# Layer 0 attention: softmax sums by four column tiles of TensorE, and inverses taken in packed form

**Trace summary.** How to read it: one execution, slowest core, us unless ns; L and a number is a source line. 1 busy time by engine, 2 the same in 40 slices (tenths; PEclk the granted TensorE clock), 3 DMA queues, 4 the chain that set the end, 5 groups by cost and what they waited for, 6 DMA issues and landing times. The chain is left out here.

```text
span 2280.6 us, 30505 instructions
## 1 busy us (share of the span) xinstructions
PE 1798.1 (79%) x9076; PEld 887.0 (39%) x9090; DVE 1653.5 (73%) x3703; ACT 987.9 (43%) x1947; POOL 762.7 (33%) x659
## 2 busy tenths in 40 slices
PE   4799999996556997669979947996756888739996
PEld 2344444443342335213344422335412233437775
DVE  3576777775556883489944867863568999779998
ACT  1334444442423663239841013761255766335552
POOL 2455555552130221300010131221015666434443
PEclk8899999997777997779998977996867998759998
DMA  4343443330004110331100032100010000020000
GB/s 126 92 94 88 97 93 89 92 79 12 17 9 142 44 37 2 115 94 38 37 3 0 0 114 75 46 23 5 17 40 17 0 0 0 11 83 1 0 0 19
DMA packets 98010, 105.64 MB, mean 46 GB/s; under 512 B 27650, under 2 KB 72196, under 8 KB 97252
## 3 DMA queue, kind: packets, MB, share of 16 engines
q1 hardware_dynamic: 97892, 104.18, 16.9%
HBM read 36.49 MB, written 19.92 MB: 25 GB/s over the span
## 5 line engine op out<-in xcount | busy, mean ns | idle before, releaser
L2214 ACT ACTIVATE l0a_core_probs<-bank 128x512 f32<-128x512 f32 x256 | 151.9, 598 | 185.0 <-PE bank L2128 177.5
L538 PE MATMUL bank<-stg_k_st,stg_q_st 48*128 48x512 bf16 (+3 forms) x768 | 172.0, 349 | 51.4 <-PEq L266 46.4
L2037 DVE TENSOR_REDUCE l0a_core_rowmax<-bank 128x1 f32<-128x512 f32 x256 | 169.3, 667 | 47.0 <-PE bank L2015 46.5
L1503 POOL TENSOR_TENSOR l3scan_hc<-l3scan_state,l3scan_c_sb 128x512 f32<-128x512 f32 x128 | 162.1, 1269 | 82.3 <-DVE l3scan_state L1485 73.0
L554 PE MATMUL bank<-stg_q_st,stg_k_st 64*128 64x512 bf16 (+3 forms) x768 | 165.6, 334 | 24.5 <-ACT l1a_core_probs L610 8.2
L1443 PE MATMUL bank<-l3scan_hc,ident 128*128 128x512 f32 x256 | 153.2, 689 | 30.1 <-DVE l3m_zs L1495 21.0
L591 DVE TENSOR_REDUCE l1f_core_rowmax<-bank 128x1 f32<-128x512 f32 x256 | 154.3, 671 | 10.0 <-PE bank L538 10.0
L2015 PE MATMUL bank<-l0a_core_k_hi,l0a_core_q_split 128*128 128x512 f32 x256 | 127.7, 508 | 42.2 <-DMA l0a_core_q_split<-l0a_core_q_rest 29.8
L610 ACT ACTIVATE l1f_core_probs<-bank 128x512 f32<-128x512 f32 x256 | 138.0, 602 | 44.3 <-PE bank L554 41.0
L1485 DVE TENSOR_TENSOR_SCAN l3scan_state<-l3scan_decay,bank 128x512 f32<-128x512 f32 x128 | 154.1, 1209 | 1.5 <-ACT l3scan_decay L1465 1.5
L1765 POOL TENSOR_TENSOR l3e_hid_lo<-l3e_hid,l3e_hid_hi 128x512 fp32r<-128x512 f32 x72 | 100.8, 1401 | 136.4 <-DVE l3e_hid_hi L1756 136.4
(11 more groups left out here) (495 smaller groups left out, 4078.1 us busy)
## 6 DMA issues: line engine op xcount, KB each, us to landing
l0a_core_q_t<-l0a_core_q_t SPq DMA_DIRECT2D x128, 64.0 KB, 2.0
l0a_core_q_split<-l0a_core_q_hi SPq DMA_DIRECT2D x64, 128.0 KB, 2.3
l0a_core_q_max<-l0a_core_q_hi SPq DMA_DIRECT2D x64, 128.0 KB, 2.3
l0a_core_q_split<-l0a_core_q_rest SPq DMA_DIRECT2D x64, 128.0 KB, 2.3
l3g_w<-in_l3f_w SPq DMA_DIRECT2D x18, 256.0 KB, 5.9
l0a_core_k_t<-l0a_core_k_t SPq DMA_DIRECT2D x64, 64.0 KB, 2.0
l0a_core_k_lo<-l0a_core_k_rest SPq DMA_DIRECT2D x32, 128.0 KB, 2.3
stg_q_st<-l1a_q_scr SPq DMA_DIRECT2D x32, 96.0 KB, 2.5
```

The costliest lines, as they stand in the source:

```text
L538: nc.tensor.matmul(bank_of["m", n][:, 0:keys_to(qt)], q_st[g][half(r), j, qt * P:(qt + 1) * P], k_st[g][half(r), j, 0:keys_to(qt)], start= ...
L1503: nc.gpsimd.tensor_tensor(hc[n % HC_RING][:, :], state[n % RING][:, :], c_sb[n % RING][:, :], ALU.mult).then_inc(hc_done, 1)
L2037: ins = nc.vector.tensor_reduce(rowmax[p % 2][:, s:s + 1], src[:, :], AX.X, ALU.max)
L2214: nc.scalar.activation(probs[p % 2][:, kt, h, :], e_bank[(p + s + (s >= SUM_AT)) % 2][:, :], ACT.Exp, scale=scale).then_inc(exp_done, 1)
```

**Old kernel.**

| what | value |
|---|---|
| median of 3 runs | 2286.45 us |
| the profiled execution: its time, its span | 2282.32 us, 2280.6 us |
| PE busy, 100 to 200 us, clock 1.00 | 94.31 us of 100 |
| DVE, ACT, POOL busy, 100 to 200 us | 71.80, 40.77, 56.21 us |
| transposes of the maxima of two units that follow each other start at | 255.88 and 270.64 us |
| last product of the sums starts, last multiplication by inverses starts | 540.90 us, 546.0 us |
| placing a part of q: size, median from issue to landing | 128 KB, 2.3 us |

**Computes.**

```python
q = (x @ Wq).reshape(B, L, 16, 64)
k = (x @ Wk).reshape(B, L, 4, 64)
v = (x @ Wv).reshape(B, L, 4, 64)
q = q * cos + _rotate_half(q) * sin
k = k * cos + _rotate_half(k) * sin
qg = q.reshape(B, L, 4, 4, 64)
attn = softmax(einsum('bqkgd,bskd->bkgqs', qg, k) * 64 ** -0.5, axis=-1)
out = einsum('bkgqs,bskd->bqkgd', attn, v).reshape(B, L, 1024) @ Wo
```

**Change tried.** TensorE sums all four key tiles of both heads itself. It uses four column tiles of 32 output rows: rows 0 to 31 get head 0 of key tiles 0 and 2, rows 32 to 63 head 0 of key tiles 1 and 3, and the other two the same for head 1. GpSimd's additions are gone. ScalarE copies the bank to `sums`. SyncE gathers one row of each column tile into `packed` (128 partitions with 4 tokens each), VectorE adds the two rows of a head and takes the reciprocals of 8 elements per partition, SyncE stores them to DRAM and spreads them over 64 partitions for each head. The output's multiplication moves from step 0 to step 2 of its unit, the product with Wo from step 3 to step 4.

```diff
+SUM_TILE = 32
+SUM_ROWS = P // SUM_TILE
...
-            total = [sc.sb(f"total{i}", [P, 2, SEQ]) for i in range(2)]
+            sums = [sc.sb(f"sums{i}", [P, SEQ]) for i in range(2)]
+            packed = [sc.sb(f"packed{i}", [P, SUM_ROWS, TPS]) for i in range(2)]
+            packed_inv = [sc.sb(f"packed_inv{i}", [P, 2, TPS]) for i in range(2)]
             inv = [sc.sb(f"inv{i}", [P, SEQ]) for i in range(2)]
+            inv_scr = [sc.scratch(f"inv_scr{i}", [2, SEQ], F32) for i in range(2)]
-            ones = sc.sb("ones", [P, A_DH])
+            ones = sc.sb("ones", [P, SUM_TILE])
...
             def pe_sum(pe, unit, later=SUM_AT - 1):
 
                 b, p = at(*unit, 1)
-                wait_unit(pe, summed, unit, 1, 1)
                 pe.wait_ge(exp_done, A_STEPS * (number(unit) + 1) + later)
-                for h in range(2):
-                    nc.tensor.matmul(e_bank[(p + SUM_AT) % 2][half[h], :], ones[:, :], total[unit[1] % 2][:, h, :], start=True, stop=False)
-                for h in range(2):
-                    mm = nc.tensor.matmul(e_bank[(p + SUM_AT) % 2][half[h], :], ones[:, :], probs[unit[1] % 2][:, TPS - 1, h, :], start=False, stop=True)
+                for i in range(TPS // 2):
+                    for j in range(SUM_ROWS):
+                        mm = nc.tensor.matmul(e_bank[(p + SUM_AT) % 2][SUM_TILE * j:SUM_TILE * (j + 1), :], ones[:, :],
+                                              probs[unit[1] % 2][:, 2 * i + j % 2, j // 2, :], start=i == 0, stop=i == TPS // 2 - 1)
                 mm.then_inc(s_ready, 1)
 
...
             def pe_unit(pe, b, p):
                 for s in range(A_STEPS):
                     pe_e(pe, b, p, s)
-                    if s == SUM_AT and is_real(at(b, p, -2)):
+                    if s == SUM_AT + 1 and is_real(at(b, p, -2)):
                         pe_y(pe, at(b, p, -2))
                     if s == SUM_AT - 1 and is_real(at(b, p, -1)):
...
-            def dve_invert(dve, unit, i):
-                cols, piece = slice(i * SEQ // PIECES, (i + 1) * SEQ // PIECES), inv[unit[1] % 2]
-                dve.wait_ge(s_kept, number(unit) + 1)
-                nc.vector.reciprocal(piece[:, cols], piece[:, cols]).then_inc(inverted, 1)
+            def slot_rounds(unit):
+
+                return PAIRS // 2 * unit[0] + unit[1] // 2 + 1
+
+            def dve_invert(dve, unit):
+                i = unit[1] % 2
+                dve.wait_ge(sums_packed[i], 16 * SUM_ROWS * slot_rounds(unit))
+                nc.vector.tensor_tensor(packed_inv[i][:, :, :], packed[i][:, 0:SUM_ROWS:2, :], packed[i][:, 1:SUM_ROWS:2, :], ALU.add).then_inc(added, 1)
+                dve.wait_ge(added, number(unit) + 1)
+                nc.vector.reciprocal(packed_inv[i][:, :, :], packed_inv[i][:, :, :]).then_inc(inverted, 1)
 
             def dve_norm(dve, unit):
                 b, p = unit
-                dve.wait_ge(inverted, PIECES * (number(unit) + 1))
+                dve.wait_ge(inv_spread[p % 2], 32 * slot_rounds(unit))
                 wait_unit(dve, y_step, at(b, p, -2), 1, 1)
                 dve.wait_ge(pv_done, TPS * (number(unit) + 1))
                 nc.vector.tensor_tensor(o_n[p % 2][:, :], o_bank[p % 2][:, :], inv[p % 2][:, :], ALU.mult).then_inc(normed, 1)
...
             def dve_unit(dve, b, p):
                 last, listed = at(b, p, -1), numbered(b, p)
                 for s in range(A_STEPS):
+                    if s == 2 and is_real(at(b, p, -2)):
+                        dve_norm(dve, at(b, p, -2))
                     for n, use in listed:
                         if step_of(use) == s:
                             dve_use(dve, n, use)
-
-                    if 3 <= s < 3 + PIECES and is_real(last):
-                        dve_invert(dve, last, s - 3)
-                    if s == 0 and is_real(at(b, p, -2)):
-                        dve_norm(dve, at(b, p, -2))
+                    if s == 5 and is_real(last):
+                        dve_invert(dve, last)
...
                 rope = at(b, p, 3)
                 for s in range(A_STEPS):
                     kt, h = divmod(s, 2)
-                    if h == 0:
-                        wait_unit(act, pv_done, at(b, p, -2), TPS, kt + 1)
-                    if s == 2 * (TPS - 1):
+                    if s == 0:
                         wait_unit(act, s_ready, at(b, p, -2), 1, 1)
-                    if s == 0:
-                        wait_unit(act, summed, at(b, p, -2), 1, 1)
                     act.wait_ge(e_ready, A_STEPS * (PAIRS * b + p) + s + 1)
                     nc.scalar.activation(probs[p % 2][:, kt, h, :], e_bank[(p + s + (s >= SUM_AT)) % 2][:, :], ACT.Exp, scale=scale).then_inc(exp_done, 1)
...
             def act_sum(act, unit):
                 p = unit[1]
                 act.wait_ge(s_ready, number(unit) + 1)
-                wait_unit(act, normed, at(*unit, -2), 1, 1)
-                nc.scalar.copy(inv[p % 2][:, :], e_bank[(p + 1 + SUM_AT) % 2][:, :]).then_inc(s_kept, 1)
+                if is_real(at(*unit, -2)):
+                    act.wait_ge(sums_packed[p % 2], 16 * SUM_ROWS * slot_rounds(at(*unit, -2)))
+                nc.scalar.copy(sums[p % 2][:, :], e_bank[(p + 1 + SUM_AT) % 2][:, :]).then_inc(s_kept, 1)
...
                 if is_real(rope):
                     for what in "qk" if keyed(rope) else "q":
                         pool_rope(pool, rope, numbered(b, p), what)
-                wait_unit(pool, s_ready, at(b, p, -2), 1, 1)
-                pool_total(pool, (b, p), 1)
                 if is_real(rope):
                     pool_q_low(pool, rope)
                     if keyed(rope):
                         pool_k_low(pool, rope)
-                pool_total(pool, (b, p), 2)
-
-            def pool_total(pool, unit, kt):
-                u, i = number(unit), unit[1] % 2
-                pool.wait_ge(exp_done, A_STEPS * u + 2 * (kt + 1))
-                if kt > 1:
-                    pool.wait_ge(pool_step, u + kt - 1)
-                add = nc.gpsimd.tensor_tensor(total[i][:, :, :], total[i][:, :, :] if kt > 1 else probs[i][:, 0, :, :], probs[i][:, kt, :, :], ALU.add)
-                add.then_inc(summed if kt == TPS - 2 else pool_step, 1)
...
+            def sp_pack(sp, unit):
+                i = unit[1] % 2
+                sp.wait_ge(s_kept, number(unit) + 1)
+                for j in range(SUM_ROWS):
+                    sp.dma_start(packed[i][:, j, :], sums[i][SUM_TILE * j:SUM_TILE * j + 1, :].rearrange("o (c t) -> o c t", t=TPS)).then_inc(
+                        sums_packed[i], 16)
+
+            def sp_store(sp, unit):
+                i = unit[1] % 2
+                sp.wait_ge(inverted, number(unit) + 1)
+                sp.dma_start(inv_scr[i].rearrange("h (c t) -> c h t", t=TPS), packed_inv[i][:, :, :]).then_inc(inv_stored[i], 16)
+
+            def sp_spread(sp, unit):
+                i = unit[1] % 2
+                sp.wait_ge(inv_stored[i], 16 * slot_rounds(unit))
+                for h in range(2):
+                    sp.dma_start(inv[i][half[h], :], inv_scr[i][h:h + 1, :].to_broadcast([A_DH, SEQ])).then_inc(inv_spread[i], 16)
+
             def sp_unit(sp, b, p):
-                turn, rope = at(b, p, 1), at(b, p, 3)
+                turn, rope, last = at(b, p, 1), at(b, p, 3), at(b, p, -1)
                 if is_real(rope):
                     for what in "qk" if keyed(rope) else "q":
                         sp_swap(sp, rope, numbered(b, p), what)
                 if is_real(turn):
                     sp_maxima(sp, use_of(numbered(b, p), "turn", 0), turn)
+                if is_real(last):
+                    sp_pack(sp, last)
                 if is_real(rope):
                     sp_place_high(sp, rope)
+                if is_real(last):
+                    sp_store(sp, last)
+                if is_real(rope):
                     sp_place_low(sp, rope)
-                    if keyed(rope):
-                        sp_place_keys(sp, rope)
+                if is_real(last):
+                    sp_spread(sp, last)
+                if is_real(rope) and keyed(rope):
+                    sp_place_keys(sp, rope)
                 if is_real(rope) and keyed(rope):
                     sp_values(sp, rope)
...
                     run(sp, sp_unit)
+                    sp_pack(sp, END)
+                    sp_store(sp, END)
+                    sp_spread(sp, END)
...
                     run(dve, dve_unit)
                     dve_norm(dve, at(*END, -1))
-                    for i in range(PIECES):
-                        dve_invert(dve, END, i)
+                    dve_invert(dve, END)
                     dve_norm(dve, END)
```

More of the change, by code:

```diff
@@ L1881, in attention64 @@
             probs = [sc.sb(f"probs{i}", [P, TPS, 2, SEQ]) for i in range(2)]
-            total = [sc.sb(f"total{i}", [P, 2, SEQ]) for i in range(2)]
+            sums = [sc.sb(f"sums{i}", [P, SEQ]) for i in range(2)]
+            packed = [sc.sb(f"packed{i}", [P, SUM_ROWS, TPS]) for i in range(2)]
```

(10 more changed lines are left out.)

**Predicted.** It took SyncE's in-order issues ahead of q's low part as the bound: a loop of 15.4 us against 14.76, 19 us over some 30 pairs, plus 6 us for the last pair, about 25 us slower: 2310 us, range 2275 to 2345.

**After the run.** Run time went up by 3.6%.

The changed kernel takes 2370.98 us (median of 4 runs, 2367.7 to 2373.85) against 2288.03 us before: the ratio is 1.036, 95% interval 1.0338 to 1.0385. It is 83 us slower.

The account below looks back on a forecast made before the run.

Parts of the forecast that it names:

- The low part of q lands too late, and SyncE's issues decide it: Layer 0 attention: the first product for the row maxima waits until q's low part is placed, a placement SyncE issues.
- The loop from m0 to the next m0 takes 15.4 us, against 14.76: Layer 0 attention, per pair of heads: summed steps between first row-maxima products give 15.4 us; the period before was 14.76.
- The 5.2 us: Loop's term on TensorE: from the first product for the row maxima to the transpose, 5.2 us per pair.
- SyncE's part: Loop's terms after the transpose: maxima's issue 0.6 and 1.3 us, gathers 2.45, high part 2.45, store 0.6, low part 1.2, landing 1.6.
- What stands ahead of the placement delays it: SyncE's queue: four gathers ahead of q's high part (2.45 us) and one store ahead of its low part (0.6) lengthen the loop.
- the prediction's own figure for the issues: SyncE: about 15.5 issues per pair become 22.5, 14 us of a period of 14.76.
- The last pair exposes the chain, plus 6 us: End of attention: gather, store and spread take about 9.5 us where four reciprocals took 3.7, plus 6 us.
- TensorE's sums stay at about 2 us per pair: TensorE: eight products for the sums instead of four; if four column tiles stream together, still about 2 us per pair.
- the additions of GpSimd delayed the low part of q: GpSimd's two removed additions delay the subtraction making q's low part: it ends at 261.17, its placement is issued at 261.20.
- VectorE's reciprocals had idle time around them: VectorE: the four removed reciprocals of 936 ns per pair, 3.7 us, were on an engine that had idle time.

**Why the prediction was right in direction and wrong in size.**

I predicted 2310 us with a range of 2275 to 2345, slower by some 25 us; measured were 2371 us against 2288, slower by 83.

**The main cause.** The change adds seven issues per unit to the 15.5 of SyncE, which issues in order. At 0.62 us each that is 14 us of issues, where a unit had taken 15.02 us. The unit grows to 17.12 us, 65 us over the 31 steps: SyncE's stretch from the transpose of the maxima to m0 (the first product for the row maxima, which needs the low part of q) goes from 9.1 to 10.9 us, and TensorE's stretch from m0 to the next transpose from 5.9 to 6.4. Shown from two sides: seven needless issues of 16 bytes each, added to the kernel before, took it from 2287 to 2344 us (units of 16.98), and the changed kernel with its seven transfers issued by GpSimd early enough took 2302 us instead of 2371 (units of 14.85). Issued by GpSimd too late they gained little, 2362 us: VectorE then waited 72.5 us of 400 for the gathers, and 18.2 with them issued early.

**"The low part of q lands too late, and SyncE's issues decide it": right.** TensorE stood idle for 2.4 to 3 us ahead of m0 in the units read from the trace of the changed kernel.

**"The loop from m0 to the next m0 takes 15.4 us, against 14.76": this is the step that failed.** The loop was the right one; its sum was too small. It took 17.2 us as the mean of 25 units: 10.9 us from the transpose to m0, where the prediction had 10.2, and 6.4 from m0 to the transpose, where it had 5.2. Three things were missed.

- The 5.2 us came from a unit without a key head, and the 14.76 us it was set against from one with a key head, two kinds that take turns. The trace before already had 6.5 us from m0 to the transpose for the other kind (264.15 to 270.64). After the change the two kinds take 5.3 and 6.15 us where the products run at full speed, 5.7 on average, half a microsecond more than the 5.2.
- Behind some of its waits TensorE's products took 0.63 us instead of 0.40. In one such stretch, from 323.5 to 331.3 us, the granted clock was 0.78, and in stretches of 100 us it fell from 0.98 to 1.00 down to 0.94 to 0.97. In 10 of 25 units this lengthened the way from m0 to the transpose, to 6.6 to 9.0 us. An estimate from these units: 6.4 on average against 5.7, so 0.65 us per unit or 20 us in all. No run measures it by itself.
- SyncE's part was 0.7 us too small. A small slip is in its terms: two issues in 1.28 us, as the row says, make 4.5 us for seven, not 4.3.

The rows of the trace before for the 6.5 us:

```profile
264.15 0.47 PE L2015 MATMUL bank<-l0a_core_k_hi,l0a_core_q_split 128*128 128x512 f32 x1
...
270.64 0.27 PE L2019 MATMUL bank<-ident,l0a_core_rowmax 128*8 128x128 f32 x1
```

**"What stands ahead of the placement delays it": right for the changed kernel, but only one of two loops.** In its trace SyncE still waits 45 us of 400 for the maxima, so the issues behind the low part of q fit beside TensorE's work there. But with seven needless issues in the sizes of the change's own, all behind the low part, where by this sum they are nearly free, the kernel before still took 2347 us. An engine that issues in order has a sequence that closes on itself each unit: what is behind the placement delays the next swap of q, and through it the next placement. With the changed kernel's own transfers behind the low part, and what needs the inverses two steps later, it took 2428. At 14 of 15 us the prediction's own figure for the issues said that little room was left in either loop; it was read as still fitting.

**"The last pair exposes the chain, plus 6 us": mis-sized, 13 us.** The last unit alone costs 7: from ScalarE's copy of the sums to the last multiplication it takes 11.0 us, where it took 4.0 (541.97 to 546.01). The trace of the changed kernel has, at the end:

```profile
611.85 0.58 ACT L2234 COPY l0a_core_sums<-bank 128x512 f32<-128x512 f32 x1 [9.37 <-PE bank L2153]
612.46 2.43 SPq L2275 DMA_DIRECT2D l0a_core_packed<-l0a_core_sums  x4
616.37 0.17 DVE L2190 TENSOR_TENSOR l0a_core_packed_inv<-l0a_core_packed 128x8 f32<-128x8 f32 x1 [9.05 <-DMA l0a_core_packed<-l0a_core_sums]
616.57 0.20 DVE L2192 RECIPROCAL l0a_core_packed_inv<-l0a_core_packed_inv 128x8 f32<-128x8 f32 x1
616.80 0.36 SPq L2281 DMA_DIRECT2D l0a_core_inv_scr<-l0a_core_packed_inv  x1
619.37 1.11 SPq L2287 DMA_DIRECT2D l0a_core_inv<-l0a_core_inv_scr  x2
622.88 0.69 DVE L2199 TENSOR_TENSOR l0a_core_o_n<-bank,l0a_core_inv 128x512 f32<-128x512 f32 x1 [6.10 <-DMA l0a_core_inv<-l0a_core_inv_scr]
```

The other 6 lie with the unit before it, whose inverses nothing hides either: TensorE waited 3.7 us for that multiplication too, and the sums of the last unit stand behind it.

**"TensorE's sums stay at about 2 us per pair": right,** 1.92 us. That the additions of GpSimd delayed the low part of q fits the runs too: the new sums alone made the kernel 16 us faster (2271 us), though that run took other waits away with them. Of this gain nothing is seen in the changed kernel: with the old sums and seven needless issues the unit took 16.98 to 17.26 us in three runs, with the new sums and the real seven 17.12.

**"VectorE's reciprocals had idle time around them": not contradicted.** They took 119 us of VectorE, and no run removes them alone. With the old reciprocals and the new sums the unit is 14.47 us, with packed inverses issued by GpSimd 14.85, so no gain from removing them is seen.

Open: why the two loops, with the issues ahead of the low part and behind it, come to nearly the same 17 us; how much of the 2.1 us per unit the lower clock makes, beyond the estimate above; and what the changed kernel would take with fewer than seven issues on SyncE.

**What to carry to other kernels.**

An engine that only issues transfers has a budget like any other: count its issues per period and compare with the period, before adding any. Then follow its order round once, with the waits for results of its own transfers: part of those waits stays when issues are added (74 us of 400 here, of 151). Here seven issues, 4.3 us, made a unit of 15.0 us about 2 us longer, wherever they stood and however few bytes they moved; a transfer that replaces work on an engine with idle time is then a loss. Sum the loop for each kind of unit, not for one. When work is moved to another engine's queue, look first for the in-order engine that will wait for it: the seven transfers issued by GpSimd cost 75 us against the kernel before with the gathers behind GpSimd's own work on the low parts, and 16 with them ahead of it.

**What the runs showed of the hardware.**

- One issue on SyncE takes 0.61 us for 16 bytes to one partition (2.43 us for four), for 2 KB to 128 partitions (2.49 for four) and for 128 KB (0.60). It is not always so: two of 16 bytes that read DRAM took 0.71 us together, and the store of the packed inverses took 0.37 us where SyncE had stood still before it and 0.59 where it had not. The section "Issuing engines are not separate DMA queues" of the Trainium skill's page "DMA: Bandwidth & Descriptors" says that starting transfers from several engines saves only the sequencer's time, which is usually small beside the transfer. The trace agrees on what is saved; that time was no small matter here: 2371 us with the seven on SyncE, 2302 with them on GpSimd.
- GpSimd issued four gathers in 2.17 us (0.54 each). With it issuing, the swaps of q by SyncE took a median of 3.0 us to land, 2.0 before.
- Four column tiles of 32 columns, each with its own stream of 512 float32 columns, took no longer together than two of 64: 1.92 us for eight products, about 1.9 for four.
